# Two attention layers in one launch: loads and fillers in another order, and the second pair's output in two banks

**Profiler page.** How to read it: one execution, slowest core, us unless ns; L and a number is a source line. 1 busy time by engine, 2 the same in 40 slices (tenths; PEclk the granted TensorE clock), 3 DMA queues, 4 the chain that set the end, 5 groups by cost and what they waited for, 6 DMA issues and landing times.

```text
span 86.7 us, 3044 instructions; the slowest of 8 cores (80.4 to 86.7 us)
## 1 busy us (share of the span) xinstructions
PE 72.8 (84%) x1378; PEld 48.0 (55%) x1378; DVE 45.8 (53%) x99; ACT 23.2 (27%) x36; POOL 6.2 (7%) x13
## 2 busy tenths in 40 slices
PE   5999886999999999199999729999999999849400
PEld 5986522975979995198974215233533565623300
DVE  0025499303993004923608993872969749526540
ACT  0604098670329120000280044010260018000020
POOL 7383000000000000000000000000000000200020
PEclk9999999999999999965999999655899999999997
DMA  0959998996000111022799950000000000030003
GB/s 7 238 127 320 328 213 187 218 252 236 3 8 8 11 13 21 5 25 54 141 86 212 386 206 17 0 8 0 0 0 0 8 0 0 8 121 0 0 0 121
DMA packets 7003, 7.77 MB, mean 90 GB/s; under 512 B 2896, under 2 KB 5200, under 8 KB 6992
## 3 DMA queue, kind: packets, MB, share of 16 engines
q1 hardware_dynamic: 6272, 7.03, 32.1%
q10 hardware_dynamic: 720, 0.56, 2.2%
HBM read 6.94 MB, written 0.52 MB: 86 GB/s over the span
## 4 chain that ended last, share of the span: by engine, by line
PE 57%; issue 16%; DMA 8%; DVE 8%; ACT 5%; ACTq 2%; POOLq 1%; POOL 1%
PE tx L338 10%; PE sc L383 9%; DMA few_sb<-in_few 8%; PE pv L429 6%; PE sc L405 6%; PE tx L462 6%; PE sc L392 3%; PE tx L330 3%; PE pv L441 2%; PE pv L445 2%; DVE mp L706 2%; ACT qm L578 2%; PE tx L346 2%; PE tx L322 2%; PE tx L314 2%
## 5 line engine op out<-in xcount | busy, mean ns | idle before, releaser
L706 DVE TRANSPOSE_TENSOR_REDUCE mp<-sc 128x32 f32<-128x1024 f32 x12 | 14.5, 1236 | 19.7 <-PE sc L383 9.9
L598 ACT ACTIVATE pT<-sc 128x1024 f32<-128x1024 f32 x12 | 11.7, 1023 | 12.5 <-PE sc L405 12.3
L338 PE MATMUL tx<-xT_sb,wq_sb 128*128 128x128 f32 x64 | 9.1, 302 | 2.0 <-issue 2.0
L338 PEld LDWEIGHTS tx<-xT_sb,wq_sb 128*128 128x128 f32 x64 | 8.4, 212 | 2.4 <-issue 2.4
L462 PE MATMUL tx<-wo_sb,o 128*128 128x512 f32 x16 | 9.2, 678 | 0.0
L429 PE MATMUL pv<-pT,v1b 64*32 64x64 f32 x512 | 7.4, 235 | 1.6 <-issue 1.6
L736 DVE STREAM_TRANSPOSE tr<-pv 128x512 f32<-128x512 f32 x6 | 4.2, 703 | 8.1 <-PE pv L429 6.2
L405 PEld LDWEIGHTS sc<-mT,few_sb 128*128 128x128 bf16 x96 | 5.7, 98 | 5.0 <-issue 3.9
L405 PE MATMUL sc<-mT,few_sb 128*128 128x128 bf16 x96 | 6.5, 219 | 2.3 <-issue 1.7
L429 PEld LDWEIGHTS pv<-pT,v1b 64*32 64x32 f32 x512 | 5.9, 110 | 4.5 <-issue 4.3
L383 PE MATMUL sc<-qm,k 32*32 32x256 f32 x256 | 7.4, 383 | 0.1
(11 more groups left out here) (89 smaller groups left out, 87.6 us busy)
## 6 DMA issues: line engine op xcount, KB each, us to landing
wq_sb<-in_wq SPq DMA_DIRECT2D x2, 512.0 KB, 8.3
wo_sb<-in_wo SPq DMA_DIRECT2D x2, 512.0 KB, 8.3
cT_sb<-in_cT SPq DMA_DIRECT2D x1, 512.0 KB, 7.8
wkv_sb<-in_wkv SPq DMA_DIRECT2D x1, 512.0 KB, 4.8
xT_sb<-in_xT SPq DMA_DIRECT2D x1, 512.0 KB, 5.6
lora_b_sb<-in_lora_b SPq DMA_DIRECT2D x2, 256.0 KB, 7.0
mk_sb<-in_mask SPq DMA_DIRECT2D x4, 128.0 KB, 4.2
xn_sb<-in_xn SPq DMA_DIRECT2D x2, 256.0 KB, 6.2
```

The source lines that it names most:

```text
L338: mm(to[:, r * P:(r + 1) * P], wq_sb[:, k, r, :], xT_sb[:, k, tokens], start=(r == 0 and k == 0), stop=False)
L598: f(pT[:, q % 2, half * 2 * H:(half + 1) * 2 * H], SC[:, half * 2 * H:(half + 1) * 2 * H], ACT.Exp, scale=scale).then_inc(ac_ex, 1)
L706: v.tensor_reduce(mp[:, 2 * half:2 * half + 2].rearrange("p g k e -> p (g k e)"), SC[:, half * 2 * H:(half + 1) * 2 * H].rearrange("p (b q ...
```

**Starting point.**

| | before |
|---|---|
| time, median of 2 | 87.95 us (87.34 to 88.57) |
| the profiled execution's own time | 88.72 us |
| its span on the slowest core | 86.7 us |
| spans of the 8 cores | 80.4 to 86.7 us |
| granted TensorE clock, mean of that core | 0.934 |
| TensorE busy | 72.8 us (84%) |
| VectorE / ScalarE busy | 45.8 us (53%) / 23.2 us (27%) |
| chain of waits | TensorE 57%, issue 16%, DMA 8%, VectorE 8%, ScalarE 5% |
| largest loads, issue to landing | wq 2 x 512 KB 8.3 us; wo 2 x 512 KB 8.3; cT 7.8; few 7.2; keys 5.5 |

**Task.**

```python
# layer 0: H=512, 32 query heads, 8 key heads of 16, low-rank updates of rank 16
q = x @ Wq + 2 * (x @ Aq @ Bq);  k, v likewise from ctx
h = x + lora(softmax(q k^T / 4) v, Wo, Ao, Bo)
# layer 1: h and ctx seen as (N, C=64, T=512); 8 heads of 8, chunks of 64 along T
qh, kh, vh = proj(h0, Wq1, bq1), proj(ctx, Wk1, bk1), proj(ctx, Wv1, bv1)   # h0 = ctx
scores = qh kh^T / sqrt(8) + where(mask > 0, 0, -1e9)
out = (softmax(scores) vh @ W_out.T + b_out) * masks + h
return (out - mean(out)) * rsqrt(var(out) + 1e-5)      # over the last axis
```

**Modification.** Four things. The mask flags, the selector table `few` and the key mask are loaded in two pieces each, and the late loads (consts, wq, wo, residual input, masks) get another order and other waits. `project_v1(1)`, the second pair's v product of the second layer, goes from ahead of fold 0 to behind fold 2, with its ScalarE copy; the masked copies of q go ahead of the first v copies on ScalarE. Some fillers change places, `outputs1(0, ...)` among them, from ahead of scores 3 to among values 2. The second pair's output goes to two half-wide banks: the left 256 columns are complete ahead of `values(5, 1)`, VectorE adds and counts them ahead of `normalise(5)`, and the right columns follow.

```diff
--- before.py
+++ after.py
@@ -56,9 +56,10 @@
 C_MASKT = C_SELG + 2
 CONSTS = C_MASKT + PAIRS * 2 * QD
 
-B_SELF, B_NEG = 0, 4 * P
-FEW = B_NEG + 2 * CH
-FLAGS = PAIRS * 2 * P
+B_NEG, B_SELF = 0, 2 * CH
+FEW = B_SELF + 4 * P
+KEYS = 2 * P
+FLAGS = PAIRS * KEYS
 
 QUADS = [("second", 0, 0), ("second", 0, 1), ("first", 0, 0), ("first", 1, 0), ("second", 1, 0), ("second", 1, 1)]
 TURNED = (1, 2, 4, 6, 7, 8)
@@ -137,7 +138,7 @@
         z = sb("z", [P, PAIRS, H])
 
         warm = sb("warm", [P, P], BF16)
-        stats = sb("stats", [P, PAIRS, 6])
+        stats = sb("stats", [P, 3, 6])
         mv = sb("mv", [P, PAIRS, 2])
         vare = sb("vare", [P, PAIRS])
         minus_half = sb("minus_half", [P, 1])
@@ -152,8 +153,9 @@
 
         ld_cn = [sem("ld_cn0a"), sem("ld_cn0b"), sem("ld_cn1")]
         ld_w1 = sem("ld_w1")
-        ld_keys = sem("ld_keys")
+        ld_keys = [sem("ld_keys0"), sem("ld_keys1")]
         ld_early = sem("ld_early")
+        ld_neg = sem("ld_neg")
         ld_few = sem("ld_few")
         ld_mk = [sem("ld_mk0"), sem("ld_mk1")]
         ld_a = [sem("ld_a0"), sem("ld_a1")]
@@ -227,7 +229,7 @@
         def bank(r):
             return SC[:, r * H:(r + 1) * H]
 
-        OUT = (X, T)
+        LAST = (T[:, 0:HALF], SC[:, 0:HALF])
 
         def by_half(a):
             return a.rearrange("p g (h v) -> p g v h", v=2)
@@ -248,20 +250,26 @@
 
             sp.dma_start(cn_sb[:, 0, 0:HALF], cn[0:P, 0:HALF]).then_inc(ld_cn[0], 16)
             sp.dma_start(cn_sb[:, 0, HALF:], cn[0:P, HALF:]).then_inc(ld_cn[1], 16)
-            sp.dma_start(key_mask_sb[:], key_mask).then_inc(ld_keys, 16)
+            sp.dma_start(key_mask_sb[:, 0:KEYS], key_mask[:, 0:KEYS]).then_inc(ld_keys[0], 16)
             sp.dma_start(cn_sb[:, 1], cn[P:2 * P]).then_inc(ld_cn[2], 16)
             sp.dma_start(cT_sb[:], cT).then_inc(ld_c, 16)
-            sp.wait_ge(ld_keys, 16)
+            sp.wait_ge(ld_keys[0], 16)
             sp.dma_start(wkv_sb[:], wkv).then_inc(ld_wkv, 16)
             sp.dma_start(lora_b_sb[:, 0:2 * P], lora_b[:, 0:2 * P]).then_inc(ld_b, 16)
             sp.wait_ge(ld_c, 16)
             sp.dma_start(lora_a_sb[:, 1:], lora_a[:, 1:]).then_inc(ld_a[1], 16)
             sp.dma_start(xT_sb[:], xT).then_inc(ld_x, 16)
+            sp.wait_ge(ld_wkv, 16)
+            sp.dma_start(consts_sb[:], consts).then_inc(ld_consts, 16)
             sp.dma_start(wq_sb[:, :, 0:2], wq[:, :, 0:2]).then_inc(ld_wq[0], 16)
-            sp.wait_ge(ld_wkv, 16)
+            sp.wait_ge(ld_x, 16)
             sp.dma_start(wq_sb[:, :, 2:4], wq[:, :, 2:4]).then_inc(ld_wq[1], 16)
-            sp.dma_start(consts_sb[:], consts).then_inc(ld_consts, 16)
             sp.dma_start(lora_b_sb[:, 2 * P:2 * P + H], lora_b[:, 2 * P:2 * P + H]).then_inc(ld_bq, 16)
+            sp.wait_ge(ld_wq[0], 16)
+            sp.dma_start(key_mask_sb[:, KEYS:], key_mask[:, KEYS:]).then_inc(ld_keys[1], 16)
+            sp.dma_start(wo_sb[:, 0:2], wo[:, 0:2]).then_inc(ld_wo[0], 16)
+            sp.wait_ge(ld_bq, 16)
+            sp.dma_start(wo_sb[:, 2:4], wo[:, 2:4]).then_inc(ld_wo[1], 16)
             sp.wait_ge(ac_v0, PAIRS)
             sp.wait_ge(po_v0b, 1)
             for khi in range(2):
@@ -271,15 +279,14 @@
                             sp.dma_start(v0b[64 * b + 32 * g:64 * b + 32 * g + 32, j, khi, :, g],
                                          v0s[64 * b + 32 * khi:64 * b + 32 * khi + 32, j, g]
                                          .rearrange("p (r d) -> p r d", r=4)).then_inc(ld_v0, 16)
+            sp.dma_start(lora_b_sb[:, 2 * P + H:], lora_b[:, 2 * P + H:]).then_inc(ld_bo, 16)
             load_mask(0)
-            sp.wait_ge(pe_st, 3)
+            sp.wait_ge(ld_bo, 16)
+            sp.dma_start(xn_sb[:, 0], xn[0:P]).then_inc(ld_xn, 16)
+            sp.wait_ge(ld_mk[0], 32)
             load_mask(1)
-            for j in range(PAIRS):
-                sp.dma_start(xn_sb[:, j], xn[j * P:(j + 1) * P]).then_inc(ld_xn, 16)
-            sp.wait_ge(pe_fold, 6)
-            sp.dma_start(lora_b_sb[:, 2 * P + H:], lora_b[:, 2 * P + H:]).then_inc(ld_bo, 16)
-            for half in range(2):
-                sp.dma_start(wo_sb[:, 2 * half:2 * half + 2], wo[:, 2 * half:2 * half + 2]).then_inc(ld_wo[half], 16)
+            sp.wait_ge(ld_xn, 16)
+            sp.dma_start(xn_sb[:, 1], xn[P:2 * P]).then_inc(ld_xn, 16)
 
             sp.wait_ge(dv_out, 1)
             sp.dma_start(out[0:P, :], z[:, 0]).then_inc(st_out, 16)
@@ -385,8 +392,8 @@
                                           skip_group_check=True)
                     if layer == "second":
                         if first == 0:
-                            pe.wait_ge(dv_flags, 1)
-                            pe.wait_ge(ld_few, 16)
+                            pe.wait_ge(dv_flags, j + 1)
+                            pe.wait_ge(ld_neg, 16)
                         for r in groups:
                             rows = slice(r * QD, r * QD + 2 * PARTS)
                             last = mm(bank(r), flags[rows, j, cq],
@@ -451,7 +458,8 @@
 
                 for c2 in range(2):
                     for n in range(2):
-                        to = OUT[j][n * S:(n + 1) * S].rearrange("p (u x c q) -> p u c x q", u=2, x=2, c=2)[:, cq, c2]
+                        half = LAST[cq] if j else X[:, cq * HALF:(cq + 1) * HALF]
+                        to = half[n * S:(n + 1) * S].rearrange("p (x c q) -> p c x q", x=2, c=2)[:, c2]
                         last = mm(to, w1o_sb[c2], o1n[:, j, cq, :, n], start=(opens and c2 == 0),
                                   stop=(closes and c2 == 1), skip_group_check=True)
                 return last
@@ -459,14 +467,25 @@
             def outputs0(j, reps, opens=False):
 
                 for r in reps:
-                    mm(OUT[j][:], o0[:, j, r].rearrange("p b q -> p (b q)"), wo_sb[:, r], start=opens, stop=False,
+                    mm(X[:], o0[:, j, r].rearrange("p b q -> p (b q)"), wo_sb[:, r], start=opens, stop=False,
                        skip_group_check=True)
+
+            def last_pair(side, reps):
+
+                for r in reps:
+                    mm(LAST[side], o0[:, 1, r].rearrange("p b q -> p (b q)"), wo_sb[:, r, side * HALF:(side + 1) * HALF],
+                       start=(r == 0), stop=False, skip_group_check=True)
+
+            def finish_last(side):
+
+                mm(LAST[side], low_o[:, 1], bo_sb[:, side * HALF:(side + 1) * HALF], start=False, stop=False,
+                   skip_group_check=True)
 
             def finish_outputs0(j, closes):
 
                 pe.wait_ge(ac_low, 3 + j)
                 pe.wait_ge(ld_bo, 16)
-                return mm(OUT[j][:], low_o[:, j], bo_sb, start=False, stop=closes, skip_group_check=True)
+                return mm(X[:], low_o[:, j], bo_sb, start=False, stop=closes, skip_group_check=True)
 
             pe.wait_ge(dv_warm, 1)
             for i in range(WARM):
@@ -489,18 +508,15 @@
             pe.wait_ge(ld_a[0], 16)
             pe.wait_ge(ld_c, 16)
             low_rank(0, T[:, 0:HALF], [cT_sb[:, k, :] for k in range(KT)])
-            pe.wait_ge(ac_qm, 4)
-            pe.wait_ge(ac_k1, 3)
-            project_v1(1, V)
             fold(0)
             project_k0()
             scores(1)
-            pe.wait_ge(ac_v1, 4)
-            values(0, 0)
             pe.wait_ge(dv_qm, 3)
             project_v0(0)
+            pe.wait_ge(ac_k1, 3)
+            values(0, 0)
+            project_v0(1)
             values(0, 1)
-            project_v0(1)
             pe.wait_ge(ld_x, 16)
             pe.wait_ge(ld_a[1], 16)
             pe.wait_ge(ac_k0, 2)
@@ -509,26 +525,28 @@
             pe.wait_ge(ac_v0, 2)
             pe.wait_ge(ld_wq[0], 16)
             project_q0(0, range(2), X)
+            values(1, 0)
             pe.wait_ge(ld_wq[1], 16)
             project_q0(0, range(2, 4), X)
             finish_q0(0, X)
             project_q0(1, range(1), T)
             scores(2)
-            values(1, 0)
-            project_q0(1, range(1, 3), T)
+            project_q0(1, range(1, 2), T)
             values(1, 1)
-            project_q0(1, range(3, 4), T)
+            project_q0(1, range(2, 4), T)
             finish_q0(1, T)
             fold(2)
-            pe.wait_ge(ac_q0, 1)
+            pe.wait_ge(ac_q0, 2)
+            project_v1(1, TX)
+            scores(3)
+            values(2, 0)
+            pe.wait_ge(ac_v1, 4)
+            mm(T[:, 0:1], w1bias_sb, b1v_sb, **ONE).then_inc(pe_bias, 1)
             pe.wait_ge(dv_on, 1)
             outputs1(0, 0, opens=True)
+            values(2, 1)
             pe.wait_ge(dv_on, 2)
             outputs1(0, 1)
-            scores(3)
-            mm(T[:, 0:1], w1bias_sb, b1v_sb, **ONE).then_inc(pe_bias, 1)
-            values(2, 0)
-            values(2, 1)
             fold(3)
             scores(4)
             values(3, 0)
@@ -547,18 +565,19 @@
             outputs0(0, range(3, 4))
             pe.wait_ge(dv_on, 4)
```

(82 more changed lines are left out.)

**Estimate beforehand.** The prediction took TensorE, busy for 84% of the span, to bound the kernel. It summed 87.95 - 2.0 + 0.1 - 0.9 = 85.1 and said 85.4 us for possible losses, between 83.3 and 87.5.

**Effect.** New time over old: 0.905, so faster.

| | before | after |
|---|---|---|
| time, median | 89.18 us (10 runs, 87.34 to 90.86) | 82.58 us (11 runs, 79.99 to 84.08) |
| ratio, 95% interval | | 0.905 (0.888 to 0.922) |
| profiled execution: time, span of the slowest core | 88.72, 86.7 us | 81.89, 80.1 us |
| mean span of the 8 cores | 83.1 us | 78.3 us |
| mean granted TensorE clock of the 8 cores | 0.945 | 0.978 |

The medians are 6.6 us apart, a ratio of 0.926. The ratio in the table, 9.5% faster, compares fast runs alone, in which no die was slowed down and no run lay over 1.5% above the kernel's fastest, and of the kernel after only two runs count (79.99 and 81.04 us), so it flatters the change. The time is that of the slowest core, and the slowest core gained more (86.7 to 80.1) than the mean one (83.1 to 78.3, 4.8 us).

What follows compares the result with a forecast made beforehand.

Steps and rivals of the forecast that it cites:

- Start: Before the first fold: masks first and the second pair's v product moved away start it some 2.0 us earlier.
- the smaller early loads help it: Loads before the first fold: the smaller early ones help its earlier start; no size of their own given.
- This should carry on: From the first to the third fold: all TensorE work in a row, so the 2.0 us gain should be kept.
- Middle: Around the fourth scores: product of 1.1 now paid there, 1.02 of output sums moved behind into a wait; net +0.1.
- End: After the last values: join begins about 0.2 earlier, join and statistics 0.7 shorter; together -0.9 us.
- about half of everything: After the last values: the right columns need about half of the output products, low-rank product, join and statistics.
- The issue gap of 1.7 inside the last values should stay: Inside the last values: TensorE's gap of 1.7 us, put down to "issue", was to remain.
- have slack: Late loads: the reordered ones have slack; no size given.

**Why the prediction was right and where it went wrong.**

The prediction said 85.4 us, between 83.3 and 87.5. The time was 82.58, faster as forecast and by more than the range allowed. It started from 87.95 us, the median of two runs, and over ten the kernel before took 89.18, so the gain was 6.6 us for a forecast of 2.6. It named three places.

**Start: the part that it priced was right, and the load was left out.** It gave 2.0 us at the first fold (the product that subtracts the maxima), 1.1 for the v product and 0.9 for idle time. Measured over eight cores the fold went from 16.5 to 12.8, so 3.7. The step that failed is "the smaller early loads help it", which stood in the sum at nothing. It was read from the slowest core, where TensorE waited only 0.35 us for the selector table ahead of the first mask product; on the other seven it waited 0.8 to 2.25 us, 1.4 on the mean, and in the kernel after, with the table in two loads, on none. The wait cost more than its length: on five cores the granted clock was 0.5, the lower of its two levels, for some us soon after it, worth another 0.4 on the mean, and this went too. With the table put back into one load alone the first fold came 1.6 later. What was priced came out: from the mask product to the fold it took 6.3 us on the cores at the full clock before and 4.4 after, 1.9 for a forecast of 2.0. The v product put back alone cost 1.0 of it, and ScalarE's old order alone nothing; the 0.9 of idle time stood there only because the v product waited for ScalarE's masked copies. The prediction also had the fold bound to VectorE's first maxima, done near 13.8. They were done at 14.0 on the mean before and at 12.6 after, because the maxima themselves wait for the mask product, and so for the table. "This should carry on" up to the third fold failed in part: 2.6 of the 3.7 were left there, as a new wait for instructions (below) came in ahead of it.

**Middle: right in direction, half a microsecond short.** Moving the product behind the third fold and the output sums behind the fourth scores was to cost 0.1. The third and the fourth fold are 7.6 apart where they were 7.0, so it costs 0.5. With the product alone put back ahead of the first fold the distance stayed at 7.5: TensorE then waits for the exponentials instead.

**End: the size was near, the reason wrong.** It gave 0.9 for the two banks. From the fifth fold to the end the kernel did gain 1.4 (24.7 to 23.4), but the two banks have no part in it: with one bank the stretch from the last fold to the end took 15.55 us against 15.53. The step that failed is the sum of the half columns. It counted 0.8 for the work moved ahead of the last values, and this work took 1.4; "about half of everything" behind them was not half, as four repetitions of output products were left there instead of two, and took 1.99 us where they had taken 1.98. Against this stand 0.9 less up to the join and 0.5 less behind it. The gain came from a line that the prediction did not price, the last fold ahead of the second half of the fifth part's values: with that put back too the stretch from the fifth fold to the end took 24.9 instead of 23.4, and the kernel's time was 0.944 of the kernel before on the same chip instead of 0.927, 1.5 us.

**"The issue gap of 1.7 inside the last values should stay": wrong, and the second cause.** The gap is TensorE waiting for its own next block of 256 instructions. It stands at instruction 2748 of the kernel before, and it went because the last fold came earlier: the fetch began 3.7 to 4.3 us before TensorE reached the end of its block, on all eight cores, instead of 0.5 to 1.2. With one bank, and the last fold early or late, the same block lost nothing or 1.3 us on the mean. The gap among the q products and the one in the fourth fold went too, and one or two between the first and the third fold took their place, for a reason that no run shows: per core these idle times summed to 3.2 us before and 2.0 after. There was less of the lower clock as well. The granted clock rose from 0.945 to 0.978 on the mean, worth at most (1 - 0.945) x 83.1 - (1 - 0.978) x 78.3 = 2.8 us, an estimate that takes TensorE never to wait. How much of the lower clock comes of the gaps no run separates. Between the fourth and the fifth fold nothing in TensorE's program changed and 1.4 us vanished.

**The late loads: "have slack" was true of waits only.** With their old order back TensorE waited for none of them, and the mean span stayed at 78.2 in the profiled execution (79.3 over four, against 78.5), but the slowest core took 82.3 and the kernel 85.06 us. The fetch that the fourth fold needs began 0.2 to 2.5 us ahead instead of 3.9 to 5.0, with the load of `wo` in flight.

So the main cause of the measured outcome is that the chain of attention work starts earlier: 3.7 us at the first fold, of which 2.1 are still there at the fourth. Its largest single part is the selector table in two loads: with it in one load again the kernel took 85.40 us, 0.954 of the kernel before where the changed kernel took 0.926, the first fold came 1.6 later and the mean core ended 1.3 later over all executions. The second cause is TensorE's instruction fetch and the lower clock near it, behind the fourth fold, and it gives the other 2.7 of the 4.8 us of the mean core: 1.4 between the fourth and the fifth fold, and 1.4 from there to the end through the place of the last fold (put back: 1.5). The late loads act there too, on the slowest core above all.

**What to carry to other kernels.**

Where the time is that of the slowest of eight cores, read the term that you price on all eight: the same load wait was 0.35 us on the core of the page and 2.25 on another, and the core of the page showed least of what became the largest single part. An "issue" gap of one to two microseconds in a long straight-line program is worth locating by instruction number; if such gaps lie multiples of 256 instructions apart they can be moved off the path by giving the fetch more time: here a fold moved ahead of the block and longer instructions inside it did that, and so did late loads issued earlier. Splitting a last step in halves helps only if the half that goes first fills time in which the engine was idle; here TensorE was busy, and both halves were paid.

**What the runs showed of the hardware.**

A fetch of TensorE's next 256 instructions needs about 2.4 us from its first packet until the engine goes on. Over the traces of all eight kernels, begun 1.0 to 1.3 us before the last instruction of the block starts it leaves TensorE idle for 1.0 to 1.4, begun 0.2 to 0.7 before for 1.3 to 2.1, and begun over 2.5 before for 0.3 to 0.6 in 4 of 515 cases and less in the others. A pair of `values` halves, 256 short instructions, runs through a block in 1.5 us, so it can't hide a fetch that begins with it. With output products between the two halves, as in the kernel after, the fetch began 3.7 to 4.3 us ahead.

The lower clock came behind some gaps and not behind others. On the slowest core after, the q products (16 instructions) took 2.00 us at 23.1 and, behind the gap of 2.40, 3.78 at 28.6, which is the step between the two levels, 2.4 and 1.2 GHz:

```profile
23.11 2.00 PE L345 MATMUL tx<-xT_sb,wq_sb 128*128 128x128 f32 x16
...
28.56 3.78 PE L345 MATMUL tx<-xT_sb,wq_sb 128*128 128x128 f32 x16
```

On core 1 of the same execution they took 2.05 behind an even longer gap:

```profile
29.23 0.34 PE L436 MATMUL pv<-pT,v1b 64*32 64x64 f32 x15 [2.67 <-issue]
29.50 2.05 PE L345 MATMUL tx<-xT_sb,wq_sb 128*128 128x128 f32 x16
```

The Trainium skill, "TensorE: Matmul & The Clock Gate", Part 1, describes the lower level as the state of an engine that was idle. The trace agrees in part: cores 0 and 4 after fell to it behind such a gap, core 1 did not, and cores 2 and 5 fell to it near 51 us, where TensorE had not stood over 0.8 us at a time in the 20 us before. The two fastest cores after, at 76.5 us, had gaps too (1.5 us in all on each), and kept the full clock until their last matmul. What makes a gap cost the clock stays open.

A load wait at the start went with the lower clock more plainly. With the selector table in one load, before the change and with it put back, 8 of the 16 cores were at the lower level from about 11 us on, and all 8 had waited 0.9 us or more for that load (two more had waited 1.04 and 2.05 and kept the full clock). With the table in two loads none of the 48 cores of six kernels was.
